# Four attention layers on one core: one order of work for the whole program, from a new table of times

## What was changed

The per-turn sort is replaced by one sort over the whole program. The key of a step is its turn plus (its time + 8) / 65, so a step with a time below -8 or above 57 goes to the turn before or after. All entries of the table are new, with three decimals. The number of steps, their work, the semaphores and the buffers stay. The table and the diff are cut here to the lines that are spoken of.

```diff
--- before.py
+++ after.py
@@ -126,6 +126,7 @@
 COLS = {"bq": 0, "bk": 2, "bv": 4, "n_w": 6, "n_b": 8, "p_w": 10, "p_b": 12, "b1": 14}
 NCOLS = 22
 ROWV = {"bo": 0, "b2": 1, "g": 1, "b": 2}
+TABLE = (0, 1, 1, 2)
 AHEAD = {"A": 2, "S": 1, "O": 0, "M": -1}
 ALL = "all"
 
@@ -133,76 +134,76 @@
-    "A tokens":       (  1.24,  -0.61,   3.31),
-    "A ctx":          (  0.08,  -6.08,   2.33),
...
-    "A q":            ( 12.90,  11.64,  17.74),
...
-    "A q.term":       ( 14.95,  14.09,  20.65),
...
-    "A load":         ( 28.95,  22.46,  29.68),
...
-    "S score":        (  1.40,  -0.99,   0.92),
-    "S score+":       (  3.88,   0.97,   7.75),
-    "S max":          (  4.68,   0.18,   3.26),
-    "S neg":          ( 37.20,  32.04,  28.01),
-    "S neg.turn":     ( 34.64,  30.78,  29.41),
-    "S neg.out":      ( 50.47,  33.25,  29.68),
-    "S neg.load":     ( 44.77,  29.84,  30.57),
-    "O group+":       (  2.10,   4.20,   4.80),
-    "O st":           (  2.40,   3.03,   4.71),
-    "O st+":          (  0.53,   0.80,   0.93),
-    "O mask":         (  3.16,  -4.97,  -0.64),
-    "O exp":          (  3.79,   3.74,   5.37),
-    "O values":       (  6.38,   8.69,   7.76),
-    "O out":          (  7.07,  11.69,  10.72),
-    "M again":        ( -3.02,   2.84,  -2.52),
-    "M residual":     (  2.24,   4.45,   4.37),
-    "M divide.turn":  ( -1.05,  -5.25,  -2.36),
...
-    "M divide":       ( -7.25,  -4.14,  -3.15),
...
-    "M mlp2":         ( 29.81,  29.02,  30.25),
-    "M mlp2+":        (  1.34,   0.62,   0.49),
-    "M mlp2.out":     ( 30.81,  34.00,  33.11),
-    "M store":        ( 18.45,  33.27,  35.31),
-    "M gamma":        ( 18.81,  18.92,  17.36),
-    "M beta":         ( 21.46,  25.55,  18.77),
+    "A tokens":        ( 17.112,   3.240,  -0.531),
+    "A ctx":           (-17.029, -52.170,  -9.613),
...
+    "A q":             ( 17.715,  11.268,  18.252),
...
+    "A q.term":        ( 21.047,  14.254,  20.021),
...
+    "A load":          ( 51.938,  20.231,  25.186),
...
+    "S score":         ( 15.126,   0.774,  -3.806),
+    "S score+":        (  3.632,   0.976,   8.235),
+    "S max":           ( 26.562,   2.231,  11.756),
+    "S neg":           ( 56.357,  34.360,  37.980),
+    "S neg.turn":      ( 51.826,  33.440,  30.534),
+    "S neg.out":       ( 57.755,  42.867,  42.670),
+    "S neg.load":      ( 55.241,  60.473,  27.068),
+    "O group+":        (  2.098,   4.165,   4.163),
+    "O st":            ( -3.234,   3.625,  -1.517),
+    "O st+":           (  1.741,   0.805,   0.163),
+    "O mask":          (  0.094, -13.251,   3.780),
+    "O exp":           (  1.914,   5.307,  -1.514),
+    "O values":        (  3.617,   8.635,   6.867),
+    "O out":           (  5.822,  11.598,   8.673),
+    "M again":         ( -4.650,   3.493,  -2.967),
+    "M residual":      (-12.618,   4.822,  -1.599),
+    "M divide.turn":   (-15.944,  -9.334, -22.813),
...
+    "M divide":        ( -7.800, -13.834, -10.696),
...
+    "M mlp2":          ( 37.735,  27.738,  36.385),
+    "M mlp2+":         (  2.652,   1.322,   0.208),
+    "M mlp2.out":      ( 31.259,  50.890,  50.071),
+    "M store":         ( 18.013,  50.543,  44.852),
+    "M gamma":         ( 18.958,  13.156,  18.888),
+    "M beta":          ( 20.047,  15.194,   9.946),
 }

@@ -213,7 +214,7 @@
 
 
     steps = []
-    time = {name: times[{0: 0, 1: 1, 2: 1, 3: 2}[cfg.n]] for name, times in TIMES.items()}
+    time = {name: times[TABLE[cfg.n]] for name, times in TIMES.items()}
 
 
     time["M residual2"] = max(time["M residual2"], time["M residual"] + 0.01)
@@ -299,6 +300,24 @@
         put(split, "hi", (name, i))
         put(split + 0.4, "lo", (name, i))
     return steps
+
+
+PERIOD, OFFSET = (65.0, 65.0, 65.0), 8.0
+
+
+def whole_order():
+
+    steps = []
+    for k in range(len(LAYERS) * B):
+        s = Seq(0, 0, k)
+        period = PERIOD[TABLE[s.cfg.n]]
+        for at, i, stage, unit, n in timetable(s.cfg):
+            steps.append((k - AHEAD[stage] + (at + OFFSET) / period, stage, i, unit, s, n))
+    for cfg in LAYERS:
+        for k in (-2, 0, 1):
+            for at, i, stage, unit, n in weight_steps(cfg, k):
+                steps.append((cfg.n * B + k + (at + OFFSET) / PERIOD[TABLE[cfg.n]], stage, i, unit, Seq(cfg.n, 0, 0), n))
+    return [(stage, unit, s, n) for _, stage, _, unit, s, n in sorted(steps, key=lambda e: e[:3])]
 
 
 class Seq:
@@ -571,22 +590,11 @@
 
         def run(eng, does):
 
-            def turn(layer, j, k):
-                steps = []
-                for stage, ahead in AHEAD.items():
-                    s = Seq(layer, j, k + ahead)
-                    if s.cfg is not None:
-                        steps += [(step, s) for step in timetable(s.cfg) if step[2] == stage]
-                if isinstance(j, int):
-                    for cfg in LAYERS:
-                        steps += [(step, Seq(cfg.n, 0, 0)) for step in weight_steps(cfg, layer * B + k - cfg.n * B)]
-                for (_, _, stage, unit, n), s in sorted(steps, key=lambda e: e[0][:3]):
-                    if (stage, unit) in does:
-                        does[stage, unit](s, n)
-
-            for k in range(-2, NL * B + 1):
-                turn(0, 0, k)
-
+            for stage, unit, s, n in order:
+                if (stage, unit) in does:
+                    does[stage, unit](s, n)
+
+        order = whole_order()
         block = mem.enter_context(nc.Block())
```

## What the kernel has to compute

```python
# layer 0
q = x @ Wq + bq;  k = ctx @ Wk + bk;  v = ctx @ Wv + bv       # per head: 8 features
attn = softmax(q k^T / sqrt(8) + mask);  x = layernorm(attn v @ Wo + bo + x) * gamma + beta
# layers 1 and 2; h is the context and x, one after the other
q = x @ q_w + q_b;  k, v = split(h @ kv_w + kv_b)             # per head: 16 features
a = softmax(where(mask, q k^T / 16, -inf)) v @ out_w + out_b + x
x = gelu(rmsnorm(a) * w @ mlp_w1 + b1) @ mlp_w2 + b2 + x
# layer 3
q = layernorm(x) @ q_w + q_b;  k, v = ctx @ k_w + k_b, ctx @ v_w + v_b
a = softmax(q k^T / 4, masked) v @ cproj_w + cproj_b + x
x = a + gelu(layernorm(a) @ fc_w + fc_b) @ proj_w + proj_b
```

## The kernel as it stood

| | before |
|---|---|
| median of 3 runs | 1540.33 us (1539.82 to 1544.26) |
| the profiled execution, its time and its span | 1546.53 us, 1544.7 us |
| PE (TensorE) busy | 1170.7 us, 76% |
| DVE (VectorE) busy | 908.1 us, 59% |
| ACT (ScalarE) busy | 556.7 us, 36% |
| POOL (GpSimd) busy | 449.7 us, 29% |
| mean granted TensorE clock | 0.816 |

### Its profile

One profiled execution on the slowest core, in us unless ns is written; L12 is line 12 of the kernel. 1 busy time (PEld: TensorE's weight loads), 2 busy tenths in 40 slices (PEclk: granted clock), 3 DMA queues, 4 the chain that ended last, 5 costly groups with the idle time before them and its releaser, 6 DMA issues. The chain is left out here.

```text
span 1544.7 us, 25959 instructions
## 1 busy us (share of the span) xinstructions
PE 1170.7 (76%) x9520; PEld 883.8 (57%) x9520; DVE 908.1 (59%) x2609; ACT 556.7 (36%) x1090; POOL 449.7 (29%) x443
## 2 busy tenths in 40 slices
PE   1356655546766999999999989999898867878775
PEld 1233433334443767777667767677676656666555
DVE  1467766667646756556655666565665565566432
ACT  5012222112213554444544445544445333333321
POOL 2001111111101622332423443223333353333332
PEclk9976666666658988989888998988988877788887
DMA  3331223343155324444225552244522232333200
GB/s 50 50 54 32 39 39 43 51 70 48 23 76 97 67 42 66 69 71 57 57 47 76 105 85 43 48 61 70 90 27 45 58 90 45 49 49 53 37 15 21
DMA packets 102278, 85.58 MB, mean 55 GB/s; under 512 B 28408, under 2 KB 96776, under 8 KB 102152
## 3 DMA queue, kind: packets, MB, share of 16 engines
q1 hardware_dynamic: 102152, 83.92, 33.8%
HBM read 31.96 MB, written 8.40 MB: 26 GB/s over the span
## 5 line engine op out<-in xcount | busy, mean ns | idle before, releaser
L1125 DVE TENSOR_REDUCE peak<-bank 128x1 f32<-128x320 f32 (+1 forms) x544 | 265.8, 498 | 158.8 <-PE bank L704 155.1
L704 PE MATMUL bank<-stacks 97*128 97x64 bf16 (+1 forms) x1280 | 213.5, 268 | 178.4 <-DMA stacks<-k_term 146.1
L704 PEld LDWEIGHTS bank<-stacks 97*128 97x128 bf16 x1280 | 89.1, 112 | 251.0 <-issue 182.5
L972 ACT ACTIVATE p_lat<-bank 128x512 f32<-128x512 f32 x256 | 148.2, 600 | 75.8 <-PE bank L737 72.5
L1347 POOL TENSOR_TENSOR h_t_lo<-h_full,h_t_hi 128x512 fp32r<-128x512 f32 x96 | 123.4, 1285 | 122.1 <-DVE h_t_hi L1224 122.1
L761 PE MATMUL bank<-p_ctx,va_ctx 128*32 128x256 f32 x1280 | 119.5, 450 | 44.0 <-DVE o_t L1162 36.7
L928 ACT ACTIVATE o_full<-bank,col 128x256 f32<-128x256 f32 x64 | 26.9, 472 | 344.2 <-PE bank L628 344.2
L597 PE MATMUL bank<-y_t_hi,w_hi 128*128 128x256 f32 x384 | 119.5, 311 | 7.2 <-POOL y_t_lo L1341 5.6
L737 PE MATMUL bank<-stacks 99*128 99x256 bf16 x512 | 110.5, 309 | 13.7 <-ACT p_lat L972 7.8
L597 PE MATMUL bank<-w_hi,h_t_hi 128*128 128x256 f32 x384 | 114.6, 298 | 2.3 <-POOL h_t_lo L1347 2.3
L1319 POOL TENSOR_TENSOR xb<-xr,row 128x256 f32<-128x256 f32 x64 | 46.7, 750 | 232.9 <-DMA xr<-in_x 232.9
(11 more groups left out here) (132 smaller groups left out, 3021.6 us busy)
## 6 DMA issues: line engine op xcount, KB each, us to landing
stacks<-q_term SPq DMA_DIRECT2D x192, 128.0 KB
stacks<-k_term SPq DMA_DIRECT2D x96, 160.0 KB
w_raw<-in_w SPq DMA_DIRECT2D x38, 256.0 KB, 3.7
x_in<-y_out SPq DMA_DIRECT2D x24, 256.0 KB, 2.9
xc<-x_in SPq DMA_DIRECT2D x24, 256.0 KB, 3.8
xr<-x_in SPq DMA_DIRECT2D x24, 256.0 KB, 3.3
c_raw<-in_ctx_t SPq DMA_DIRECT2D x32, 64.0 KB, 4.0
xc<-in_x SPq DMA_DIRECT2D x8, 256.0 KB, 7.9
```

The lines of the kernel that those rows point to most:

```text
L704: last = pe.matmul(tile(S0, n)[:, i * cfg.keys:(i + 1) * cfg.keys], stack_q(s)[0:KS, h0 + i, t * P:(t + 1) * P], stack_k(s)[0:KS, kv, :], ...
L972: act.activation(dst.rearrange("p a s -> p (a s)"), src, ACT.Exp).then_inc(exp_done, 1)
L1125: dve.tensor_reduce(peak[:, t, h0:h0 + cfg.spu], src, AX.X, ALU.max).then_inc(peak_done, 1)
```

## On the chip

Change in run time: -4.4%.

The kernel after takes 1471.2 us (median of 4 runs, 1468.34 to 1478.0) against 1540.07 us for the kernel before (median of 4, 1536.31 to 1544.26). The ratio is 0.9559, with a 95% interval of 0.9517 to 0.96: faster by 4.4%, or 68.9 us.

A forecast was written before the change was run, and what follows sets the result against it. It took TensorE as near its limit in layers 1 and 2, and layer 0 as a loop through the `stacks` buffers. Gains of 40 us (layer 0) and 8 us (layer 3) gave 1540 - 48 = 1492 us, range 1450 to 1535.

The forecast's parts named there:

- the term that failed: Layers 1 and 2: the prediction left their gain at zero.
- A turn of layer 0 is a copy of about 20 us and a stretch of O of 24.6 us: Layer 0, 44.6 us a turn: O should end earlier with S behind it, filling the copy's time.
- 5 us a turn in layer 0, 40 us in all: Layer 0: 5 us taken out of the 24.6 us of each turn, over eight turns 40 us.
- Layers 1 and 2 left at zero: Middle layers: no gain counted, TensorE being 92.92 us busy of 100 and most steps keeping their order.
- The bound of 7%: Layers 1 and 2: at most about 7% to win, with TensorE busy 92.92 us of 100.
- Layer 3, 8 us: Layer 3, PE busy 74.37 of 100: may give 1 us per turn, 8 us.
- The way to the other side: Layers 1 and 2: maxima copy behind the store delays O, 3 us in 16 turns, 1588 us; chance of slower 0.15.

## Afterwards

### Why the prediction was right, and what in it was wrong

The direction and the time were right: 1492 us was forecast, between 1450 and 1535, and 1471.2 us was measured. The main cause of the gain is where work stands in the engines' queues, in two places. In layer 0 the scores and maxima of S no longer stand between the steps of O: with them put back the kernel took 1499.6 us, 28 us more. In layers 1 and 2 the scores that wait for the k copy no longer stand first in the turn, and the context is loaded a turn early: with the old head of the turn the kernel took 1490.33 us, and with the context load held inside its turn 1500.95. By the stores of the two profiled runs, which differ by 78 us, 35.8 us are gained up to the last store of layer 0, 27.8 us in layers 1 and 2, and 15.4 us in layer 3. The range did not depend on the term that failed: the two kernels in which the gain of layers 1 and 2 is undone, at 1490.33 and 1500.95 us, lie within 9 us of the forecast.

- **A turn of layer 0 is a copy of about 20 us and a stretch of O of 24.6 us, and the second gets shorter.** Right. The border between the two was read 1.4 us early, at a score of S and not at the first matmul of O. Measured at the latter, the copy took 21.3 us before and 21.1 after in the turns shown, and the stretch of O fell from 23.2 to 19.9 us. With three entries of the table put back, so that S lies between the steps of O again, it took 23.3 us, the turns of layer 0 went from 41.1 to 44.5 us, and the whole kernel took 1499.6 us. With S moved behind O as the only change to the old table, the kernel took 1523.65 us.
- **5 us a turn in layer 0, 40 us in all.** A little too much: 3.5 us a turn (44.7 to 41.1), nearly all of it from the stretch of O. That S would fill the time of the copy at no cost was right: its maxima are copied 16.3 us after the store instead of 10.8, and stage O still starts 21.1 us behind it. With the 9.4 us gained in filling the pipeline, the sum up to the last store of layer 0 is 35.8 us, close to the 40 by luck, through a term that was not in it.
- **Layers 1 and 2 left at zero, because TensorE was near its limit and most steps keep their order there.** This is the step that failed. 27.8 us came from there. Laid side by side, the two kernels agree in the order of about two thirds of TensorE's steps there, and a third, nearly all of it steps of S, stands elsewhere. TensorE was busy 92% of that stretch, but busy at a granted clock of 0.90: each turn began with a wait of about 2 us for the k copy, and behind it the clock stood at half for some 6 to 10 us. The bound of 7% took this busy time as fixed. In eleven turns 22.9 us were gained, 17.1 of them as busy time at a clock of 0.93, and 5.8 as idle time. With the old head of the turn put back in these layers, the wait for the k copy returned with 19.4 us in eleven turns, the clock went to 0.90, the turns took 46.8 us for 45.0, and the kernel 1490.33 us. With the times held inside the turn, the context load alone moved in these layers; the vector engine waited 27.3 us for it in eleven turns, TensorE 32.2 us for the maxima behind it instead of 14.6, the clock was 0.90, the turns took 47.4 us and the kernel 1500.95 us. The two parts are not enough by themselves: put alone into the old table they made 1551.53 us. Which further steps of the column are needed stays open.
- **Layer 3, 8 us.** 15.4 us were measured from the last store of layer 2 to the last of all, so the term was half of what it was. No part of it comes from crossing a border: with the times held inside the turn that stretch took 286.1 us, with the change 288.3, before 303.7. Nor does it come from the sort over the whole program: in the two kernels that had this sort and the old column of layer 3 the stretch took 303.7 and 304.2 us. It is the new column that gave it; which steps of it was not tried.
- **The way to the other side: the copy of the maxima behind the store, 3 us a turn in layers 1 and 2.** The wait came, but TensorE stood for that copy 3.1 us in eleven turns in all, five waits of at most 0.8 us. The copy is issued right behind the store, in one turn at 776.75 us for a store at 776.34, and the transposes of the attention output and the first scores stand ahead of the step that reads it, at 780.16.

One order over the whole program is worth 30 of the 69 us by letting steps cross a turn border: that much was lost with every step held inside its turn, and in layers 1 and 2 it is one step, the context load a turn early, that makes use of it. Without new times the sort is worth nothing in layers 1 to 3: with their old columns the turns of layers 1 and 2 took 47.1 us and layer 3 303.7 us, both as before.

### What to carry to other kernels

Where engines run in a fixed order, look at what stands first after each pause: a step that waits for a transfer holds up all that stands behind it in its engine's queue, so put work that is ready ahead of it and issue the transfer a turn early. A stretch with a busy share of 92% is not at its limit while its granted clock is below 1: of the 22.9 us gained in eleven turns here, 17.1 were busy time and only 5.8 idle time. And look at a pair of steps that share a ring of banks when one of them is moved: where the score stood 3.2 units of the table ahead of its maximum instead of 1.5, with two banks, a turn of 45.0 us became one of 55.5, and with the old distance back (and one more step with it) it took 46.8.

### What the runs showed of the hardware

The granted clock fell to half after a short pause, and not each time. Two turns of the kernel after, of layers 1 and 2; in each, three windows of 2 us from the store and the whole turn, in the second also one window 12 us behind the store. The columns are the length, the busy us of PE, PEld, DVE, ACT and POOL, the granted clock, the DMA share and GB/s:

```profile
599.31:601.31 2.00, 0.82 (x8) 0.58 (x6) 1.51 (x9) 0.54 (x2) 0.00 (x0) 1.00 0.85 162
601.31:603.31 2.00, 1.47 (x11) 0.78 (x11) 1.20 (x4) 0.84 (x2) 0.72 (x1) 1.00 0.57 147
603.31:605.31 2.00, 2.00 (x20) 1.68 (x16) 0.94 (x3) 1.78 (x3) 1.77 (x2) 1.00 0.51 170
599.31:641.00 41.69, 39.25 (x364) 30.55 (x363) 29.48 (x83) 22.77 (x45) 15.37 (x14) 1.00 0.43 66
776.34:778.34 2.00, 0.81 (x8) 0.58 (x6) 1.51 (x9) 0.54 (x2) 0.00 (x0) 1.00 0.70 161
778.34:780.34 2.00, 1.48 (x9) 0.83 (x11) 1.10 (x4) 0.84 (x2) 0.73 (x1) 0.95 0.56 173
780.34:782.34 2.00, 2.00 (x13) 1.44 (x10) 1.14 (x3) 1.45 (x2) 1.67 (x2) 0.50 0.77 265
788.34:790.34 2.00, 2.00 (x29) 1.04 (x31) 1.81 (x8) 1.89 (x4) 0.55 (x1) 1.00 0.00 0
776.34:821.30 44.96, 42.71 (x368) 33.59 (x367) 29.86 (x84) 23.08 (x47) 16.65 (x15) 0.92 0.43 67
```

In both turns TensorE did nearly the same around the border, 0.82 and 1.47 us busy, 0.81 and 1.48 us busy, with no single wait longer than 1.26 us. In the first the clock stayed at 1.00 (2.4 GHz) and TensorE was busy 39.25 us in the turn; in the second it was granted 0.50 (1.2 GHz) right behind, and TensorE was busy 42.71 us, 3.5 us more. What decides between them these rows do not show. The Trainium skill says in "TensorE: Matmul & The Clock Gate", section "What's actually happening", that the throttled state is the default and that activity releases it; the fall to 0.50 behind the pause and the return to 1.00 under load agree with it.
